# Graph network on one core: the first layer's setup in two passes, the gathered table of all nodes first

**Profile.** One profiled execution on the slowest core, in us unless ns is written; L12 is line 12 of the kernel. 1 busy time (PEld: TensorE's weight loads), 2 busy tenths in 40 slices (PEclk: granted clock), 3 DMA queues, 4 the chain that ended last, 5 costly groups with the idle time before them and its releaser, 6 DMA issues.

```text
span 9264.7 us, 183189 instructions
## 1 busy us (share of the span) xinstructions
PE 6624.3 (72%) x41106; PEld 5180.1 (56%) x41106; DVE 5390.0 (58%) x10027; ACT 5839.1 (63%) x16681; POOL 6701.8 (72%) x7038
## 2 busy tenths in 40 slices
PE   6777787776677777777667777777777555555555
PEld 5666666665566666666556666666643333333333
DVE  4777777775588677778456555555565333333334
ACT  3666666664466666666446666666656777777776
POOL 4777777776777777777677777777765777777775
PEclk8999999998899999999889999999998777777777
DMA  6555555664455555665445555566555111111112
GB/s 148 161 163 160 162 163 158 157 164 124 124 157 161 160 160 163 157 157 163 137 139 159 156 163 164 168 159 156 162 195 186 54 54 54 54 54 54 54 54 67
DMA packets 897435, 1252.05 MB, mean 135 GB/s; under 512 B 187691, under 2 KB 604715, under 8 KB 896381
## 3 DMA queue, kind: packets, MB, share of 16 engines
q1 hardware_dynamic: 656660, 785.18, 27.0%
q0 software_dynamic: 224992, 461.63, 21.3%
q10 hardware_dynamic: 15408, 0.88, 0.1%
HBM read 824.72 MB, written 424.03 MB: 135 GB/s over the span
## 4 chain that ended last, share of the span: by engine, by line
POOL 39%; issue 24%; DMA 17%; PE 7%; ACT 5%; ACTq 4%; POOLq 2%; DVE 1%; SPq 0%; DVEq 0%
POOL agg L918 27%; DMA agg<-tab_b,idx_all 14%; POOL work L975 9%; PE ps L1285 4%; ACT agg L1402 3%; DMA work<-z_tab,work 2%; POOL work L890 2%; POOLq L911 2%; ACTq L1387 2%; ACTq L1402 1%; PE ps L1261 1%; PE ps L1262 1%; ACT tab_a L1502 0%; DVE tab_a L2284 0%; ACT agg L1334 0%
## 5 line engine op out<-in xcount | busy, mean ns | idle before, releaser
L918 POOL DMA_INDIRECT agg<-tab_b,idx_all x4992 | 4765.2, 955 | 1647.8 <-issue 1134.9
L1036 PE MATMUL ps<-tab_a 128*128 128x128 f32 x20544 | 3021.3, 281 | 5.5 <-issue 5.5
L1036 PEld LDWEIGHTS ps<-tab_a 128*128 128x128 f32 x20544 | 2819.6, 199 | 5.8 <-issue 5.8
L1402 ACT ACTIVATE agg<-agg 128x128 f32 x5136 | 1165.8, 297 | 2304.4 <-POOLq L904 2215.1
L1034 PE MATMUL ps<-ident,agg 128*128 128x128 f32 x5136 | 1462.0, 285 | 1448.6 <-ACT agg L1402 1349.2
L1765 DVE TENSOR_TENSOR_SCAN agg<-agg,ps 128x512 f32<-128x512 bf16 x1284 | 1638.8, 1276 | 982.5 <-PE ps L1043 978.6
L975 POOL DMA_INDIRECT work<-z_tab,work x1708 | 1611.6, 944 | 575.9 <-issue 455.9
L1285 PE MATMUL ps<-tab_a,work 128*128 128x256 f32 x3416 | 1224.5, 521 | 918.9 <-DMA work<-z_tab,work 639.6
L1391 ACT ACTIVATE tab_a<-tab_a 128x256 f32 x5136 | 1702.5, 404 | 20.0 <-issue 11.1
L1034 PEld LDWEIGHTS ps<-ident,agg 128*128 128x128 f32 x5136 | 744.3, 145 | 1685.6 <-issue 1526.3
L1285 PEld LDWEIGHTS ps<-tab_a,work 128*128 128x128 f32 x3416 | 838.0, 257 | 1305.8 <-DVE tab_a L2284 1114.2
(11 more groups left out here) (280 smaller groups left out, 3244.3 us busy)
## 6 DMA issues: line engine op xcount, KB each, us to landing
agg<-row_two SPq DMA_DIRECT2D x1284, 256.0 KB
scan_rows<-agg SPq DMA_DIRECT2D x1284, 256.0 KB
agg<-tab_b,idx_all POOLq DMA_INDIRECT x4992
z_tab<-tab_a SPq DMA_DIRECT2D x84, 512.0 KB, 3.4
work<-z_tab,work POOLq DMA_INDIRECT x1708, 2.5
tab_b<-work SPq DMA_DIRECT2D x42, 448.0 KB, 3.1
work<-in_x SPq DMA_DIRECT2D x26, 448.0 KB, 5.3
z_tab<-work SPq DMA_DIRECT2D x14, 512.0 KB, 3.8
```

What stands on the lines that cost most here:

```text
L918: g.indirect_dma_start(ring[:, to:to + P], None, tab_b, bass.IndirectOffsetOnAxis(ap=idx_all[:, c:c + 1], axis=0)).then_inc(s_rows[G % HG] ...
L1036: last = mm(to, tabs[at.s][:, t, h * P:(h + 1) * P], hot_t[at.s][:, h, t * P:(t + 1) * P], start=False, stop=(h == 1))
L1402: last = a_(rows[s][:, t, :], ring[:, bass.ds(slot[t], P)], ACT.Copy)
```

**Timings so far.**

| | us |
|---|---|
| measured, median of 3 | 9258.53 |
| the profiled execution's own time | 9266.54 |
| its span in the profile | 9264.7 |
| PE busy | 6624.3 (72%) |
| DVE busy | 5390.0 (58%) |
| ACT busy | 5839.1 (63%) |
| POOL busy | 6701.8 (72%) |
| gathers of the three edge layers (L918 POOL, x4992) | 4765.2, 955 ns each |

**Task.**

```python
def edge_conv(x, src, dst, W1, b1, W2, b2, n):
    xi, xj = x[dst], x[src]
    m = concatenate([xi, xj - xi], axis=-1)
    h = relu(m @ W1 + b1) @ W2 + b2
    agg = segment_max(h, dst, n)
    return where(isfinite(agg), agg, 0.0)

y = edge_conv(relu(edge_conv(relu(edge_conv(x, ...)), ...)), ...)
x = layernorm(x + y)
# relational part: mean of x[dst] per (relation, src), times the relation's weights
agg = segment_sum(x[dst] * (1 / deg)[row][:, None], row, 8 * n).reshape(8, n, 128)
x = layernorm(x + relu(einsum('rij,rnj->ni', weights, agg)))
```

**Change tried.** The first layer's setup is written anew. Pass one takes each chunk of x^T (copied into `table` itself, which has room for all nodes) through the gathered product and the store. Pass two makes the own table from it, chunk by chunk and in place. x is loaded into four buffers instead of two. Block numbers, ring slots, needs and frees are gathered as float columns, transposed on TensorE and stored in one piece as 46 rows of 128, where before four transposing stores wrote single elements. The ring gets its own buffer; it lay over the setup's scratch. The first two windows of src are loaded straight from the input and turned into indices early, so the first gathers no longer wait for the first edge stage; the first weights and src windows are loaded by ScalarE's queue. All count products sit in pass one (`counts`: behind chunk 2 on PV_FULL, 3 the src windows, 5 on PV_START, 6 on PV_TILES, 7 on PV_PAST, 9 on PV_BLK with the transpose of the control columns), and the first edge stage's transposes behind it.

```diff
-    ctl_rows = nc.dram_tensor("ctl_rows", (3, NQ, P), I32).ap()
-    blk_row = nc.dram_tensor("blk_row", (NQ, P), I32).ap()
+    ctl_rows = nc.dram_tensor("ctl_rows", (NCTL, P), I32).ap()      # NCTL = 3 * NQ + NJ
+        ring = sb("ring", [P, RING * P])
-        ring = a.cut(RING * P)
+        x_slot = xin + xres          # XS = 4
 # SyncE
+            def x_chunk(c):
+                k = c % XS
+                sp.wait_ge(s_xt, max(c - XS + 3, 2))
...
                 if l == 0:
-                    x_chunk(1, 0)
-                    for i in range(NC // 2):
-                        if i + 1 < NC // 2:
-                            x_chunk(i + 1, 1, whole=i + 2 < NC // 2)
-                        store_b(0, i, 0)
-                        if i + 2 < NC // 2:
-                            x_chunk(i + 2, 0)
-                        store_b(0, i, 1)
-                        if i == 2:
-                            sp.wait_ge(s_pv, PV_BLK)
-                                sp.dma_start(blk_row.rearrange("q p -> p q"), blk_i).then_inc(s_blk, 16)
-                                sp.dma_start(ctl_rows[0].rearrange("q p -> p q"), slot_i).then_inc(s_ctl, 16)
-                                sp.dma_start(ctl_rows[1].rearrange("q p -> p q"), need_i).then_inc(s_ctl, 16)
-                                sp.dma_start(ctl_rows[2, 0:NJ, :].rearrange("q p -> p q"), free_i).then_inc(s_ctl, 16)
-                        elif i == 3:
...
-                        elif i == 4:
-                            store_edges(0)
+                    for c in range(NC):
+                        if c + XS < NC:
+                            x_chunk(c + XS)
+                        store_b(0, c // 2, c % 2)
+                        if c == 1:
+                            load_src_tail()
+                        elif 2 <= c < 5:
+                            load_weights(c - 2)
+                        elif c == 5:
+                            load_last_weights()
+                        elif c == CTL_AT:                      # 11
+                            sp.wait_ge(s_pv, PV_CTL)
+                            sp.dma_start(ctl_rows, ctl_t).then_inc(s_ctl, 16)
+                    sp.wait_ge(s_ctl, 16)
+                    sp.dma_start(free_row, flat_rows(3 * NQ, NCTL)).then_inc(s_ctl, 16)
+                    for n, to in enumerate((blocks, slot_row, need_row)):
+                        sp.dma_start(to, flat_rows(n * NQ, (n + 1) * NQ)).then_inc(s_ctl, 16)
+                    store_edges(0)
 # GpSimd
-            pool.wait_ge(s_pad, 2 * 16)
-            pool.wait_ge(s_pv, PV_BLK)
+            pool.wait_ge(s_pv, PV_FROM)
...
-                    pool.wait_ge(s_ctl, 96)
+                    pool.wait_ge(s_ctl, 80)
...
-                        if l == 0 and G % (2 * P // GT) == 0:
+                        if l == 0 and G == 0:
+                            pool.wait_ge(s_idx, 1)
+                        elif l == 0 and G % (2 * P // GT) == 0:
                             pool.wait_ge(s_wo, G // (2 * P // GT) + 1)
 # TensorE, setup_products
+                def first_turn(c):
+                    pe.wait_ge(s_x0[c % XS], 16 * (c // XS + 1 + (c == NC - 1)))
+                    for b in range(CB):
+                        last = tr(flat[:, 3072 + b * P:3072 + (b + 1) * P], x_slot[c % XS][:, b, :], ident[:, :])
+                    last.then_inc(s_xt, 1)
+                def gathered_table(c):
+                    to = (1 - c % 2) * 1024
+                    pe.wait_ge(s_bf, max(c, 1))
+                    for b in range(CB):
+                        at = (c * CB + b) * P
+                        last = mm(flat[:, to + b * P:to + (b + 1) * P], table[:, at:at + P], w1[:, 0, 1],
+                                  start=True, stop=True)
+                    last.then_inc(s_tb, 1)
+                def own_table(c):
+                    to = c % 2 * 1024
+                    pe.wait_ge(s_af, max(c, 1))
+                    for b in range(CB):
+                        at = (c * CB + b) * P
+                        last = mm(flat[:, to + b * P:to + (b + 1) * P], table[:, at:at + P], wd[:, 0], start=True, stop=True)
+                    last.then_inc(s_ta, 1)
+                def counts(c):
...
+                first_turn(0)
+                for c in range(NC):
+                    pe.wait_ge(s_xs, c + 1)
+                    if c + 1 < NC:
+                        first_turn(c + 1)
+                    gathered_table(c)
+                    counts(c)
                 for s in range(2):
                     turn_edges(0, s)
-                for s in range(2):
-                    chunk(4, s)
...
-                for i in range(5, NC // 2):
-                    for s in range(2):
-                        chunk(i, s)
+                pe.wait_ge(s_wd, 1)
+                pe.wait_ge(s_bf, NC + 1)
+                for c in range(NC):
+                    own_table(c)
 # ScalarE
+            def first_copy(c):
+                act.wait_ge(s_xt, c + 3)
+                a_(chunk_of(table, c), flat[:, 3072:3072 + CB * P], ACT.Copy).then_inc(s_xs, 1)
+            def first_b(c):
+                act.wait_ge(s_tb, c + 3)
+                after(act, s_bd[c % 2], 16 * (c // 2))
+                a_(bout[c % 2], flat[:, of:of + CB * P], ACT.Copy).then_inc(s_bf, 1)
+            def first_chunks():
+                first_copy(0)
+                for c in range(NC):
+                    if c + 1 < NC:
+                        first_copy(c + 1)
+                    first_b(c)
 # VectorE, first layer
-                    first_sums(0, 0)
-                    first_sums(0, 1)
+                    first_sources()
                     window_counts()
+                    evict_first_sources()
                     tile_counts()
-                    first_sums(1, 0)
                     tiles_past()
-                    first_sums(1, 1)
                     tile_blocks()
...
+                    control_rows()
+                    for part in range(4):
                         edge_stage(0, part)
                     for s in range(2):
                         evict_edges(0, s)
                     more_weights()
                     relation_weights()
-                    for i in range(5, NC // 2):
+                    for i in range(NC // 2):
                         for s in range(2):
                             first_sums(i, s)
```

More of the change, by code:

```diff
@@ L65, in gnn_kernel @@
     NQ = -(-NT // P)
+    NCTL = 3 * NQ + NJ
     NTP = NQ * P
@@ L183, in gnn_kernel @@
         past = a.cut(NTP, F32, NS)
-        blk_f = a.cut(NQ)
-        blk_i = a.cut(NQ, I32)
+        ctl_f = a.cut(NCTL)
+        blk_f = ctl_f[:, 0:NQ]
+        ctl_t = a.cut(P, I32, NCTL)
         from_f = a.cut(NQ)
@@ L372, in gnn_kernel @@
         s_pt = sem("s_pt")
-        s_blk = sem("s_blk")
+        s_x0 = [sem(f"s_x0{k}") for k in range(XS)]
+        s_it = sem("s_it")
+        s_idx = sem("s_idx")
         s_win = [sem(f"s_win{k}") for k in range(2)]
@@ L475, in gnn_kernel @@
         PV_PAST = PV_TILES + 5
+        PV_FROM = PV_PAST + 2
         PV_BLK = PV_PAST + 13
+        PV_CTL = PV_BLK + 1
         NW = 15
@@ L606, in _, with load_src_tail, load_weights @@
                              ).then_inc(s_last, 16)
-            sp.dma_start(src_pad[0:E], src).then_inc(s_pad, 16)
+            QF = E // (P * P)
+            sp.dma_start(src_pad[QF * P * P:E], src[QF * P * P:E]).then_inc(s_pad, 16)
             sp.dma_start(as_row(src_pad[E:E + TAIL]), pad_vals[:, TAIL:2 * TAIL]).then_inc(s_pad, 16)
[L609 to L614, removed]
+            def load_src_tail():
+                sp.wait_ge(s_pad, 2 * 16)
+                for q in range(QF, NQ):
+                    at = q % (NCH // P) * P * P
+                    of = src if at < QF * P * P else src_pad
+                    sp.dma_start(src_w[q], of[at:at + P * P].rearrange("(c e) -> c e", e=P)
+                                 ).then_inc(s_src[min(q // 2, 1)], 16)
+            def load_weights(l):
                 W1, b1, W2, b2 = params[l]
@@ L639, in store_b @@
                              bout[s].rearrange("p (b f) -> p b f", f=P)).then_inc(s_bd[s], 16)
+            CTL_AT = 11
             for l in range(3):
                 if l == 0:
-                    x_chunk(1, 0)
-                    for i in range(NC // 2):
-                        if i + 1 < NC // 2:
-                            x_chunk(i + 1, 1, whole=i + 2 < NC // 2)
-                        store_b(0, i, 0)
-                        if i + 2 < NC // 2:
-                            x_chunk(i + 2, 0)
-                        store_b(0, i, 1)
-                        if i == 2:
-                            sp.wait_ge(s_pv, PV_BLK)
-                            with nc.allow_non_contiguous_dma(reason="the tiles' blocks, once"):
-                                sp.dma_start(blk_row.rearrange("q p -> p q"), blk_i).then_inc(s_blk, 16)
```

(131 more changed lines are left out.)

54 lines of the change are left out of this document (25 added, 29 removed).

**After the run.** The edit saved 0.55% of the run time.

The changed kernel takes 9209.82 us (median of 5 runs, 9206.04 to 9211.46) against 9259.05 us (5 runs, 9257.77 to 9270.88) for the kernel before: the ratio is 0.9945, 95% interval 0.9933 to 0.9957, 49.2 us less by the medians. Measured again later, against the kernel before on the same chip, it took 9212.19 us (4 runs) against 9256.52 us (11 runs): 0.9953, interval 0.9936 to 0.9969, 44.3 us less. The profiled execution took 9206.04 us with a span of 9204.2 us.

A forecast was written before the change was run, and what follows sets the result against it. The prediction took a serial start ahead of the first layer's gather-paced loop as the bound. The first product 40 us earlier, plus a few from the ring, gave 40 to 48 us: 9258.5 - 43 = 9215 us, range 9203 to 9234.

The forecast's parts named there:

- The jam of element-wise stores: Ahead of the first layer's loop: one contiguous store of rows replaces the element-wise control-number stores, taking away about 22 us.
- The split into two passes: First layer's setup: gathers no longer wait for both products of all 14 chunks; the second pass, 24 us, runs beside them.
- The first pass at 3.2 us a chunk from 19 us on: First layer's setup: 14 chunks near 3.2 us each, plus a few microseconds of waits for counts, end near 67 us.
- The forecast's 2.66 and 4.39 us of TensorE for a chunk: First layer's setup: transpose 0.93 us plus one table product 1.73 us, or plus both products, for each chunk.
- The last window of dst near 63 us: First layer's setup: issued at 75.71 us before, it moves to about 63 us, its counts no longer interleaved with chunks.
- First gather near 76 us, first product near 98: Start of the first layer's edge loop: gathers start 50 us earlier, TensorE's first edge product 40 us earlier.
- The shift stays through the loop: First layer's edge loop and after: paced by gathers, it keeps a constant shift, 40 to 48 us of gain; nothing later lengthens.
- Gain of 40 us from the first product: Start of the first layer's loop: the first edge product comes near 98 us, 40 us earlier.
- The ring term: First layer's gathers: GpSimd can fill the 16-tile ring before the first product, so its lead grows by a few microseconds.
- The strongest way to a slower kernel: First layer's setup: longer serial chain loses the 40 us and another 20 to waits and transfers, 9280 us; slower, chance 0.02.

**Why the prediction was right.**

The kernel before took 9259.05 us, the changed one 9209.82 us; forecast were 9215 us and a range of 9203 to 9234. The main cause is that the first layer's gathers, which pace its loop, start earlier: the first at 75.45 us instead of 126.38, and the 17th, the first that needs a freed slot of the 16-tile ring, at 99.89 us instead of 147.58, 47.7 us earlier. All variants bear that out. In each the start of the 17th gather moved as the time did; the first edge product of TensorE did not in the changed kernel and in the one with two x buffers. The last columns are the shift of the layer's end in the profiled execution (first gather of its maxima) and of the median time:

| kernel | first gather | first edge product, shift | 17th gather, shift | end of layer 1, shift | time, shift of medians |
|---|---|---|---|---|---|
| before | 126.38 | 138.02 | 147.58 | 2266.6 | |
| changed | 75.45 | -37.8 | -47.7 | -46.5 | -49.2 |
| changed, measured again | 74.43 | -38.3 | -48.9 | -51.3 | -44.3 |
| changed, gathers wait for the second pass | 93.38 | -32.5 | -32.5 | -35.5 | -33.2 |
| changed, control numbers stored by element | 93.00 | -34.7 | -32.6 | -30.4 | -31.3 |
| before, control rows and four x buffers | 97.02 | -30.5 | -30.5 | -33.2 | -26.2 |
| before, control rows alone | 101.19 | -25.7 | -25.7 | -25.0 | -23.7 |
| changed, two x buffers | 100.36 | -12.0 | -22.3 | -19.1 | -20.9 |

Each shift of time is known to about 10 us by its interval, too little for a single row to separate the columns. Two things do. In the profiles the layer's end follows the 17th gather within 3.2 us in every row, and misses the first product by 7 to 13 us in three of them. And two pairs were measured on one chip each: the changed kernel against control rows and four buffers in the single pass (18.2 us apart; 17th gathers 18.4, first products 7.8), and the changed kernel with two buffers against the control rows alone (2.8 us apart; 17th gathers 3.4, first products 13.7).

Step by step:

- **The jam of element-wise stores, about 22 us: right.** The control numbers were stored element by element in four transfers (the one that held the queue for 8.57 us is the fourth of them, the third into `ctl_rows`), and these held up the loads of x behind them. With the stores as rows, alone, the first gather came at 101.19 us instead of 126.38, and the kernel took 23.7 us less. In the kernel before the transfer engines were full from 72 to 88 us and moved 25 to 29 GB/s; of 10,211 packets from 66 to 98 us, 6,185 were under 512 B, and the four stores have 5,888 elements (46 columns of 128). The Trainium skill, "DMA: Bandwidth & Descriptors", Rules for kernel authors, says that a strided last dimension becomes one descriptor for each element; the trace agrees, with those 6,185 small packets, most of which went when the stores became rows (from 60 to 98 us 6,269 became 1,109). What such a store costs is taken from the trace: 13.4 us until all four are issued (66.84 to 80.23) and 17.2 us more until the load of x behind them had landed.
- **The split into two passes, 24 us of own products (those for the table that stays on the chip) moved beside the gathers: the mechanism was right, the size too large, and the sum leaves out what it rests on.** The own products took 22.1 us, of which 17.4 lie beside gathers. With the gathers held back until the second pass had ended, the 17th came 15.2 us later and the kernel took 11 to 16 us more. The kernel before with control rows and four x buffers, still with both products in each chunk (the single pass), took 26.2 us less than before; the changed kernel, with the split, the direct src windows, the ring's own buffer and the first weights loaded from ScalarE's queue, took 18.2 us less again on the same chip. No run separates these parts, but the traces show that the split is not all of it: the last gathered products end 24.6 us earlier (67.42 for 92.04), and 10.4 of that is that the first chunk starts at 11.76 us instead of 22.12, ahead of the first count products (they count dst values to find where each block starts). The other 14.3 us are the shorter pass.
- **The four x buffers, nowhere in the prediction's sum: it left them out.** The two passes with two x buffers gave 20.9 us in all, no more than the control rows alone with the single pass. So four buffers are worth 4.2 us at the first gather in the single pass and 24.9 us in the two passes. The likely reason is the time for one chunk: a single-pass chunk takes 3.89 us of TensorE, enough to cover most of a load; a first-pass chunk takes 2.33 us (60.14 to 62.47), and a load takes 4 to 8. No run changed the chunk's length alone.
- **The first pass at 3.2 us a chunk from 19 us on, with a few for the counts, ending near 67 us: the end was right (67.42), partly by luck.** The pass proper began at 15.85 us, behind the first chunk's transposes at 11.76, so 3.2 earlier than forecast. The three large groups of count products took 9.3 us (1.37, 6.13 and 1.84) where a few were forecast. The rest is 42.2 us, 3.0 a chunk: 2.33 where nothing is in its way, the others being a wait for x of 2.5 us, half-clock stretches and hand-overs. The forecast left 3.2 us for the counts (67 - 19 - 14 x 3.2); the 6 us too few met a start that was 3 us early and chunks that were 0.2 us shorter. The forecast's 2.66 and 4.39 us of TensorE for a chunk add up records that overlap; in a row without a gap a chunk takes 2.33 and 3.89.
- **The last window of dst near 63 us: wrong, 68.27.** Its counts waited for TensorE, whose 28 small products took 6.13 us at the low clock (3.28 before). It seems to have cost little, since the last store of the gathered table was issued at about the same time (66.70 to 71.08 us).
- **First gather near 76 us, first product near 98: right** (75.45 and 100.19). From the end of the second pass (92.84) to that product it took 7.3 us, where about 4 were forecast for tables, row loads and masks.
- **The shift stays through the loop: right.** From gather 17 to the first gather of the layer's maxima took 2119.0 us before and 2120.2 after. The ring's own buffer makes no difference for the loop that shows: 2116.3 to 2119.7 us in the three kernels with the ring over the scratch, 2116.0 to 2122.3 in the five executions with its own. The move by itself was not tried; it is what lets gathers fly while the scratch is in use.
- **Gain of 40 us from the first product, "and a few more" from the ring: the second term was sized too small.** The first product came 37.8 us earlier and gather 17 came 47.7 us earlier. The ring term is the larger lead of the gathers, 24.7 us ahead of the first product instead of 11.6, cut off when the ring is full (4.77 us of wait); it is worth 10 us, not a few.

The strongest way to a slower kernel, that the chain of first pass, turns and second pass loses its gain to waits and colliding transfers, came true in part in the variant with two buffers: more than half of the gain went, not all of it.

**What to carry to other kernels.**

Where a loop is paced by one queue of gathers, as here, a setup is worth what it moves that queue's first steady item (here the 17th gather), not the first product of the loop; what else the loop needs can be made while the ring fills. A small table written element by element can cost more than its size suggests: 5,888 single elements held up what stood behind them, loads of x in the kernel before (23.7 us) and stores of the gathered table in the changed one (13 to 18 us). Transpose such a table on chip and store rows. When a pass is split so that a chunk gets shorter than its load, check whether the number of load buffers has to grow with it; here the split gave nothing without that.

**What the runs showed of the hardware that was not expected.**

The granted clock made some late loads dearer than their wait. From 80 to 88 us of the kernel before TensorE ran nothing and the granted clock was 0.50 (1.2 GHz); the first transposes behind it took 1.75 us for 0.93. In the changed kernel with two x buffers, TensorE waited 2.4 to 4.5 us ahead of six chunks. Behind four of these waits the whole chunk ran at half the clock (products 3.19 us for 1.73); behind one of 4.04 us the clock fell only within the products (0.70 from 88.7 to 94.3 us), and behind one of 3.31 us, ahead of 26.43, it stayed at 1.00. So the length of the wait alone does not tell. The mean granted clock from 60 to 96 us was 0.78, where it was 1.00 with four buffers. A wait of 3.48 us, up to 49.55, is followed by 4.71 us for a chunk's transposes and products (49.55 to 54.26) that take 2.49 us at full clock. The Trainium skill, "TensorE: Matmul & The Clock Gate", Part 1, says that the throttled clock is the default and activity releases it; by that rule a gap between chunks can cost more than its length, and the trace agrees for five of the six waits.

Even with four buffers the clock fell, behind a wait of 2.51 us for x; the stretch table of the changed kernel:

```profile
40.00:50.00 10.00, 10.00 (x52) 9.78 (x53) 0.00 (x0) 2.64 (x3) 0.00 (x0) 0.57 0.94 270
```

TensorE counts as fully busy there, at a granted clock of 0.57. The 28 count products in it took 6.13 us, where the kernel before ran the same 28 in 3.28 us at 1.00. A busy share alone does not show this; the clock column beside it does. An estimate of what the low clock cost the first pass, from the records of 40 to 56 us against the same groups at full clock: 2.85 and 0.81 us in the count products and 2.86 in the two chunks, some 6.5 us in all.
